# Scores on row tiles in a self attention, empty blocks written during an earlier stage, and a loop for the shared expert

**Profiler page.** One profiled execution on the slowest core, in us unless ns is written; L12 is line 12 of the kernel. 1 busy time (PEld: TensorE's weight loads), 2 busy tenths in 40 slices (PEclk: granted clock), 3 DMA queues, 4 the chain that ended last, 5 costly groups with the idle time before them and its releaser, 6 DMA issues. The chain is left out here.

```text
span 3094.5 us, 96068 instructions
## 1 busy us (share of the span) xinstructions
PE 2743.0 (89%) x29966; PEld 2244.5 (73%) x29967; DVE 2094.8 (68%) x6074; ACT 1741.3 (56%) x6327; POOL 1390.1 (45%) x3361
## 2 busy tenths in 40 slices
PE   2299999899999999878889699999998999999995
PEld 2288989766666666567667588888887788888884
DVE  1166666566666666564334389999996688888887
ACT  1166666455555555413556467777775666666663
POOL 0033333233333333256764377777774343434342
PEclk7599999899999999989999899999998999999997
DMA  9511111111111111023332211111111010000000
GB/s 208 48 52 53 54 53 54 47 34 39 35 38 35 38 37 36 22 70 87 78 77 65 61 38 44 41 46 41 42 42 30 21 28 23 27 23 27 24 21 11
DMA packets 270642, 143.26 MB, mean 46 GB/s; under 512 B 52000, under 2 KB 264480, under 8 KB 270496
## 3 DMA queue, kind: packets, MB, share of 16 engines
q1 hardware_dynamic: 261792, 123.45, 16.3%
q0 software_dynamic: 8704, 17.97, 1.7%
HBM read 84.54 MB, written 48.51 MB: 43 GB/s over the span
## 5 line engine op out<-in xcount | busy, mean ns | idle before, releaser
L1407 ACT ACTIVATE pr<-psS,small 128x128 f32<-128x128 f32 x1024 | 364.2, 386 | 184.7 <-DVE small L1497 167.0
L1814 ACT ACTIVATE pr<-psT 120x512 f32<-120x512 f32 (+1 forms) x512 | 277.9, 595 | 275.9 <-PE psT L1720 275.9
L1560 POOL TENSOR_SCALAR self_Qx<-self_qk,headmask 128x128 f32<-128x128 f32 x1024 | 369.2, 382 | 0.0
L1859 DVE TENSOR_REDUCE small<-psS 128x4 f32<-128x992 f32 x256 | 303.3, 1185 | 88.3 <-PE psS L1724 88.1
L1710 PE MATMUL psT<-cross_Qm,cross_xf 32*120 32x512 f32 (+1 forms) x1024 | 304.6, 637 | 34.2 <-DVE cross_xoT L1907 30.5
L926 ACT ACTIVATE pr<-psS,small 128x120 f32<-128x120 f32 x512 | 185.5, 391 | 173.5 <-DVE small L1108 170.9
L1369 PEld LDWEIGHTS psS<-self_qk,self_Qx 128*128 128x128 f32 x2048 | 254.9, 192 | 18.6 <-issue 0.3
L1369 PE MATMUL psS<-self_qk,self_Qx 128*128 128x128 f32 x2048 | 257.1, 276 | 0.0
L1407 ACT ACTIVATION_READ_ACCUMULATOR pr<-psS,small 128x1 f32 x1024 | 229.0, 224 | 0.0
L2328 DVE SCALAR_TENSOR_TENSOR experts_bgh<-experts_bth,psS 128x256 f32<-128x256 f32 x144 | 60.6, 421 | 199.9 <-ACT experts_bth L2201 199.9
L1715 PE MATMUL psS<-cross_xf,cross_Qm 32*128 32x248 f32 x1024 | 191.7, 422 | 0.5 <-DVE small L1859 0.5
(11 more groups left out here) (344 smaller groups left out, 8101.7 us busy)
## 6 DMA issues: line engine op xcount, KB each, us to landing
self_parts<-results SPq DMA_DIRECT2D x64, 192.0 KB, 2.4
experts_xb<-slots SPq DMA_DIRECT2D x144, 65.0 KB, 2.0
slots<-zeros SPq DMA_DIRECT2D x72, 128.0 KB, 5.9
self_near<-in_x SPq DMA_DIRECT2D x128, 64.0 KB, 1.9
between<-self_xo SPq DMA_DIRECT2D x128, 64.0 KB, 1.6
cross_x<-between SPq DMA_DIRECT2D x128, 64.0 KB, 1.8
cross_res<-between SPq DMA_DIRECT2D x128, 64.0 KB, 1.8
cross_cx<-in_ctx SPq DMA_DIRECT2D x128, 60.0 KB, 1.9
```

What stands on the lines that cost most here:

```text
L1407: last = act.activation(pr[e.slot % 4][:, cols], K.S[e.slot % 2][:, cols], ACT.Exp, bias=nmax[e.slot % 4][:, n:n + 1], accum_out=tot[k.slo ...
L1560: last = pool.tensor_scalar(Qx[b.slot % 2][:, h, :], qk[b.slot][:, 0:P], K.headmask[:, h:h + 1], 1.0, ALU.mult, ALU.mult)
L1814: act.activation(PT[k][0:sizes[ck], half], T[0:sizes[ck], half], ACT.Exp).then_inc(exped, 1)
L1859: dve.tensor_reduce(out, src, AX.X, ALU.max, negate=True).then_inc(maxed, 1)
```

**Starting point.**

| | before |
|---|---|
| median of 3 runs | 3097.81 us (3097.63 to 3097.95) |
| the profiled execution's own time | 3096.24 us |
| its span | 3094.5 us |
| TensorE busy | 2743.0 us (89%) |
| VectorE busy | 2094.8 us (68%) |
| ScalarE busy | 1741.3 us (56%) |
| GpSimd busy | 1390.1 us (45%) |

**Task.**

```python
# layer 0: windowed self attention (8 heads, window 16), cross attention, then
w = where(chosen, softmax(top2(x @ gate_w)), 0)
out = sum_e swiglu(x, ew1[e], ew2[e], ew3[e]) * w[e] + swiglu(x, sw1, sw2, sw3)
x = layernorm(x + out)
# layer 1: causal self attention, 16 heads of 8 features
q, k, v = split(x @ w_qkv, 3)              # to heads
q, k = rope(q), rope(k)
attn = softmax(where(causal, q @ k.T * 8 ** -0.5, min))
x = layernorm(x + (attn @ v) @ w_out)
```

**Change tried.** In the set-up, one SBUF tile of 8 empty blocks with their labels is made (`K.blank`); the first attention stores it once in four sequences and twice at its end, where the set-up stored all blocks before. In the causal self attention, the scores of head (g, m) are computed from the 32 rows of group g alone, with q masked by four patterns in one product instead of sixteen; heads are ordered by group, and the rows of the output weight are loaded in the matching order by 16 transfers instead of one. The sum of the rotated halves, the sum of the three expert parts, both normalisations and the spread of the inverse sums move from VectorE to GpSimd, the spread ahead of the others; the reciprocal comes earlier on VectorE. In the experts, the shared expert's 32 pairs run as engine loops on each engine (ScalarE's is shown). Places and names of branches that the kernel never took are removed.

```diff
+BLANKS = 8
...
+    K.blank = K.sb("blank", [P, BLANKS, ROW])
...
-            (K.rw[:, 5, :], D["L1_attn_w_out"]),
+
+            *[(K.rw[32 * m + HD * g:32 * m + HD * g + HD, 5, :], D["L1_attn_w_out"][32 * g + HD * m:32 * g + HD * m + HD, :])
+              for m in range(4) for g in range(4)],
...
-                spare = D["c_spare"].rearrange("p (b a) -> p b a", a=2)
-                sp.wait_ge(halved, 4)
-                for i in range(0, empty.shape[1], 2):
-                    sp.dma_start(empty[:, i:i + 2, 0:P], K.zeros[:]).then_inc(K.emptied, 16)
-                for i in range(0, empty.shape[1], 8):
-                    sp.dma_start(empty[:, i:i + 8, P:ROW].bitcast(U32), spare[:, i:i + 8, :]).then_inc(K.emptied, 16)
+                sp.wait_ge(halved, 5)
+                sp.dma_start(K.blank[:, :, P:ROW].bitcast(U32), D["c_spare"].rearrange("p (b a) -> p b a", a=2),
+                             allow_slow_non_contiguous=True).then_inc(spare_in, 16)
+                sp.wait_ge(spare_in, 16)
...
+                    if c.live and c.slot == 0:
+                        sp.dma_start(empty[c.p], K.blank[:]).then_inc(K.emptied, 16)
...
+                for i in range(nseq // ring, empty.shape[0]):
+                    sp.dma_start(empty[i], K.blank[:]).then_inc(K.emptied, 16)
...
-                        need(pe, masked, u.done())
                         need(pe, exped, (u - 2).done())
-                        if not cross:
-
+                        for half in range(2):
+                            pe.matmul(K.S[u.slot % 2][:, 512 * half:512 * half + 512], K.identb[:], K.causal[:],
+                                      start=True, stop=False)
+                    turn_sums(u - 3)
+                    if u.live:
+                        need(pe, masked, i.done())
+                        for m in range(J):
                             for half in range(2):
-                                pe.matmul(K.S[u.slot % 2][:, 512 * half:512 * half + 512], K.identb[:], K.causal[:],
-                                          start=True, stop=False)
-                        for n, h in enumerate(heads(j)):
-                            if n == 1:
-                                turn_sums(u - 3)
-                            last = pe.matmul(K.S[u.slot % 2][:, n * wide:n * wide + keys], Qx[i.slot % 2][:, h, :],
-                                             qk[i.slot][:, P:P + keys], start=cross,
-                                             stop=cross or n % 4 == 3)
-                        last.then_inc(S_ps, 1)
-                    else:
-                        turn_sums(u - 3)
+                                g = 2 * j + half
+                                last = pe.matmul(K.S[u.slot % 2][:, 512 * half + m * P:512 * half + (m + 1) * P],
+                                                 Qm[i.slot % 2][rows(g), m * P:(m + 1) * P], qk[i.slot][rows(g), P:2 * P],
+                                                 start=False, stop=(m == J - 1))
+                                if m == J - 1:
+                                    last.then_inc(S_ps, 1)
                     if t.live:
                         k, tj = item(t), t.slot % units
                         need(pe, pT_sb[0], t.done())
                         need(pe, pT_sb[1], t.done())
                         need(pe, oT_sb, (k - 1).done())
-                        for n in range(8):
-                            h, c = (heads(tj)[n // 2], n % 2) if cross else (heads(tj)[n], 0)
-                            first = tj == 0 and (n % 2 == 0 if cross else n < 4)
-                            final = tj == units - 1 and (n % 2 == 1 if cross else n >= 4)
-                            size = chunks[c][1]
-                            g = h // 4
-                            last = pe.matmul(W[3][32 * g:32 * g + 32, 0:P], Vx[k.slot][0:size, c, h, :],
-                                             pT[t.slot % 2][0:size, n * P:(n + 1) * P], start=first, stop=final)
-                        last.then_inc(O_ps, 1)
+                        for n, (g, m) in enumerate(heads(tj)):
+                            h = J * g + m
+                            last = pe.matmul(W[3][rows(m), 0:P], Vx[k.slot][:, 32 * h:32 * h + 32],
+                                             pT[t.slot % 2][:, n * P:(n + 1) * P], start=(g == 0), stop=(g == G - 1))
+                            if n >= 4:
+                                last.then_inc(O_ps, 1)
...
-                        turn(t, 0, dve.tensor_copy).then_inc(pT_sb[0], 1)
-                    if j == 0:
-                        if b.live:
-                            need(dve, proj_ps, b.done())
-                            need(dve, S_ps, (b - 4).done(units))
-                            need(dve, masked, (b - 4).done(units))
-                            if cross:
-                                dve.tensor_scalar(qk[b.slot][:, 0:P], W[2][:, 0:P], K.xb[:, 0:1], gain, ALU.add, ALU.mult)
-                                dve.tensor_scalar(qk[b.slot][:, P:2 * P], W[2][:, P:2 * P], K.xb[:, 1:2], None, ALU.add)
-                                need(dve, O_ps, (b - 4).done(units))
-                                put(b.slot, 1, CTX, cx[b.slot][0:CTX, :], None)
-                                put(b.slot, 0, P, W[2][:, 2 * P:3 * P], K.rowb[:, 0, :]).then_inc(proj_sb, 1)
-                            else:
-                                for s in range(2):
-                                    dve.tensor_tensor(spun[s][:], W[2][:, 2 * s * P:2 * (s + 1) * P],
-                                                      K.rope[:, 2 * s * P:2 * (s + 1) * P], ALU.mult).then_inc(halves, 1)
-                                dve.wait_ge(halves, b.done(2))
-                                dve.tensor_tensor(qk[b.slot][:], spun[0][:], spun[1][:], ALU.add).then_inc(proj_sb, 1)
+                        dve.tensor_copy(pT[t.slot % 2][:, 0:512], W[0][:]).then_inc(pT_sb[0], 1)
+                        if j == units - 1:
+                            k = item(t)
+                            need(dve, exped, t.done())
+                            need(dve, spread, (k - 2).done())
+                            dve.reciprocal(inv[k.slot % 2][:], tot[k.slot][:]).then_inc(inverted, 1)
...
-                        dve.tensor_reduce(whole[q.slot % 2][:], parts[q.slot][:].rearrange("p a d -> p d a"), AX.X,
-                                          ALU.add).then_inc(pjoined, 1)
...
-                        dve.tensor_scalar(x[q.slot][:], whole[q.slot % 2][:], pmv[q.slot % 2][:, 0:1], prs[q.slot % 2][:, 0:1],
-                                          ALU.subtract, ALU.mult).then_inc(pnormed, 1)
...
-                            dve.tensor_scalar(xo[n.slot][:], y[n.slot % 2][:], mv[n.slot % 2][:, 0:1], rs[n.slot % 2][:, 0:1],
-                                              ALU.subtract, ALU.mult).then_inc(normed, 1)
...
-                        dve.tensor_copy(invx[k.slot % 2][:].rearrange("p (h d) -> p h d", h=NH),
-                                        inv[k.slot % 2][:].rearrange("p (h a) -> p h a", a=1).to_broadcast([P, NH, HD])
-                                        ).then_inc(spread, 1)
...
+                    b, q, l, k, o = i + 1, i + 3, i + 4, i + (-1), i + (-behind)
+                    if j == 0:
+                        if b.live:
+                            need(pool, halves, b.done(2))
+                            need(pool, S_ps, (b - 4).done(2 * units))
+                            s = b.slot % 2
+                            pool.tensor_tensor(qk[b.slot][:], spun[s][:, 0, :], spun[s][:, 1, :], ALU.add).then_inc(spun_sb, 1)
+                            need(pool, spun_sb, b.done())
+                            need(pool, S_ps, (b - 2).done(2 * units))
+                            pool.tensor_tensor(Qm[s][:].rearrange("p (j q) -> p j q", j=J),
+                                               qk[b.slot][:, 0:P].rearrange("p (j q) -> p j q", j=1).to_broadcast([P, J, P]),
+                                               K.quadmask[:].rearrange("p (j q) -> p j q", q=1).to_broadcast([P, J, P]),
+                                               ALU.mult).then_inc(masked, 1)
+                        return
+                    s, z = q.slot % 2, o.slot % 2
+                    if k.live:
+                        need(pool, inverted, k.done())
+                        need(pool, inv_ps, (k - 2).done())
+                        pool.tensor_tensor(invx[k.slot % 2][:].rearrange("p (h d) -> p h d", h=NH),
+                                           inv[k.slot % 2][:].rearrange("p (h a) -> p h a", a=1).to_broadcast([P, NH, HD]),
+                                           K.zeros[:, 0, :].rearrange("p (h d) -> p h d", h=NH), ALU.add).then_inc(spread, 1)
+                    if q.live:
                         need(pool, pmeaned, q.done())
-                        need(pool, pnormed, (q - 2).done())
```

(130 more changed lines are left out.)

141 lines of the change are left out of this document (46 added, 95 removed).

**Predicted.** The issue of empty blocks ahead of the first input load and the second self attention's loop were taken to set the end: 3097.8 - 70 - 59 = 2969 us, range 2925 to 3012.

**Effect.** Faster: a run takes 3.5% less time than it did.

The kernel after takes 2989.27 us (median of 8 runs, 2984.12 to 2991.69), the kernel before 3097.77 us beside it: a ratio of 0.9647, 95% interval 0.9636 to 0.9657, or 108.5 us less. The profiled execution took 2984.54 us, its span is 2982.8 us against 3094.5.

The account below looks back on a forecast made before the run.

Parts of the forecast that it names:

- the start: Set-up's sync queue: empty blocks leave the path, first input load near 47 us instead of 117.40, about 70 us gained.
- The loop through transposes, scores, maximum and exponentials: Second (causal) self attention: this loop binds at about 8.25 us per item; TensorE, needing about 7.4, no longer does.
- The size of that loop's gain: Second self attention: 0.92 us per item times 64 items gives 59 us.
- The score passes: Second self attention: 16 passes per item, about 2.0 us, overlap on row tiles two groups at a time: 1.1 us.
- The relief of VectorE: Second self attention: VectorE needs 6.1 us per item after 8.4; no separate gain was counted for it.
- GpSimd as the new bound: Second self attention: GpSimd binds at 10.5 us per item, adds 84 us, kernel 3112 us; slower was given 0.03.
- The shared expert's loop: Experts: moves the time by a few us either way, since the scatters run beside it.

**Why the forecast held, and where it was off.**

The forecast was 2969 us with a range of 2925 to 3012 us; the kernel took 2989.27. The main cause of the outcome is the start: the sync queue no longer issues 83 us of empty blocks ahead of the first input load, which is issued at 45.28 instead of 117.40 us. With the blocks changed alone the kernel took 3020.35 us against 3086.36 on the same chip: 66 us, beside 108.5 for the whole change. The second cause is the score passes on row tiles, which shorten the causal self attention: with them at full height again, and all else as after, that stage lasted 587.8 us instead of 548.0.

The start, forecast at 70 us: right. Its trace shows 72. The forecast put the first input load at 47 us, and it stands at 45.28; the 16 loads of the reordered output weight put it 5 to 7 us later (38.11 us where they are one load, 43.56 to 44.87 with them on the same chip). Up to 2 us of that is a wait for TensorE's part of the set-up, which the forecast did not have. The change made the stores larger (18 issues for 90) and moved them, and no run does one without the other. What speaks for the place: while the zeros were issued (33.4 to 87.0 us) the DMA engines were busy throughout and moved 175 GB/s; at that rate the 18 stores of 520 KB would take, by estimate, some 54 us wherever they stand in the queue.

The loop through transposes, scores, maximum and exponentials, forecast to bind: right, as far as its two ends go. TensorE has waits again, no engine is full, and the item follows the 8.55 us of the loop. TensorE was put at 7.4 us per item, VectorE at 6.1 and ScalarE at 6.7; they are busy for 7.9, 6.5 and 6.9.

The size of that loop's gain, forecast at 0.92 us per item and 59 us in all: too large. It was 0.63 us (9.25 to 8.63, over four items) and 39 us (the stage from first to last score, 587.1 to 548.0), and these 20 us are about what the forecast of the whole was off by. The score passes were sized well, 1.1 us forecast and 1.16 measured. What failed is the step that takes their shortening over to the loop in full. Transposes to maximum went from 4.35 to 3.78 us, 0.57 less. Ahead of the scores 0.20 us were added (2.25 to 2.45 us from transposes to first score): the transpose of the sums now stands in front of them, and the first row-tile weight load idles 0.28 us behind the full-height pass ahead of it. With the passes at full height in the same order it was 2.36 us, so about half comes with the order and half with the row tiles. The passes, with that transpose out of their midst, took 0.90 us less (1.16 after 2.06, 2066.89 to 2068.95 us). Behind them the maximum starts 0.17 us after the last pass, where it was 0.04 (0.13 with full-height passes); why, no run settles. That makes 0.90 - 0.20 - 0.13 = 0.57. From the maximum on, the unit read here gained another 0.14 us (its item went from 9.26 to 8.55 us), and the longer items among the four leave 0.63.

The forecast had no second branch there either. VectorE's own chain, from the rotation products to the statistics of the expert sum, ends at the same 3.78 us: with the mask passes taken away the scores ended 0.43 us earlier and the maximum started no sooner. Moving those statistics out of the chain alone gained nothing that the runs can tell (2984.29 us beside 2987.19).

The relief of VectorE was in the forecast only as room, and so it was: with its sums back on it the stage lasted 552.1 us, with them on GpSimd 548.0. The totals (2987.39 and 2989.27 us) are from different chips and can't tell 4 us.

GpSimd as the new bound, the strongest way to a slower kernel: it did not come. It is busy for 69% of the stage, or 6.0 us per item, where 10.5 were feared: the one wide masked product takes 1.04 us, and the sixteen that it replaces had taken 5.8 (369.2 us for 64 items).

The shared expert's loop, forecast at a few us either way: no change (93.3 and 93.2 us).

The profile holds one difference that belongs to no part of the change: the first cross attention lasted 670 us in the traces of the kernel before and of one execution of the kernel after, and 678 us in another execution of the same kernel after. TensorE's granted clock tells them apart: over the stage's first 48 us it is 0.97, 0.97 and 0.75, and behind them 1.00 in all three. The trace with the blocks changed alone is one of the longer kind (677 us): its first attention ended 81 us earlier than before, its causal self attention began 72.5 us earlier. Differences of this size between two kernels were therefore read from the stage, not from the total.

**What to carry to other kernels.**

Look first at what stands on a DMA queue ahead of the first load that the engines wait for: work for a stage a thousand microseconds away took 83 us of issue there, and cost nothing that showed when it was put into fewer, larger stores and spread among the loads of a stage that left the queue room. When a step on a loop is shortened, follow the second branch that meets it: the gain ends where that one ends, and the profile, which names what ended a wait, names only one of two that end together. And an order that puts another operation, or a change of tile shape, in front of the shortened step takes back part of the gain: here about 0.1 us each.

**What the runs showed of the hardware.**

The same normalisation of 128x128 values (subtract one column, multiply by another) took 0.80 us on GpSimd, where it had taken 0.35 and 0.43 us on VectorE, and longer there than a sum of two tensors of that size. From the groups of the stage after:

```profile
L1508 POOL TENSOR_SCALAR self_x<-self_whole,small 128x128 f32<-128x128 f32 x35 | 27.9, 798 | 0.0
L1511 POOL TENSOR_SCALAR self_xo<-self_y,small 128x128 f32<-128x128 f32 x35 | 27.8, 793 | 0.0
...
L1505 POOL TENSOR_TENSOR self_two<-self_parts 128x128 f32<-128x128 f32 x35 | 15.9, 455 | 11.5 <-POOL small L1493 11.5
```

The Trainium skill's GPSIMD Engine Reference, section 4.1 (Engine selection), calls GpSimd about twice as slow for two-input operations and roughly at line rate for one-input ones; here the one-input form with two column operands was the slower of the two (0.80 us beside 0.455), and about twice as slow as on VectorE.

Two row groups at a time brought the 16 score passes from 1.95 to 1.16 us, a factor of 1.7. The Trainium skill's TensorE: Matmul & The Clock Gate, Part 3 (Packing small matmuls), states that tiles on different row groups run concurrently, 3.07 times faster with four; the trace agrees in kind for two.

Taking work off TensorE made the kernel slower: without the mask passes its granted clock, which was 1.00 between 1720 and 2260 us in the kernel after, fell below that in 12 of the 27 windows of 20 us there. From 2020 to 2028 us it was 0.79, so partly at the lower of its two levels (1.2 GHz for 2.4), after waits of about 1.2 us ahead of the transposes, where the kernel after waits 0.8; eight transposes took 1.53 us there instead of 1.09, and the stage grew from 548.0 to 559.6 us. Why these waits and not the shorter ones of the kernel after bring the clock down, no run here settles.
